# Reciprocal roots of a per-head norm iterated through a PSUM bank, in nine operations instead of eight

### What is the reference?

```python
x = x + _L0_conv_ref(_gn(x), conv_weight, conv_bias, meta_pe)
# _L1_conv_ref(_gn(x), ...), L = 3136, C = 96, 8 heads of 12
xn  = (xs - mu) / jnp.sqrt(var + EPS) * ln_g + ln_b
mid = jax.nn.silu(xn @ fc1_w + fc1_b) @ fc2_w + fc2_b
q, k, v = split_heads(xs @ qkv_w)
q = q / jnp.linalg.norm(q, axis=-1, keepdims=True)
k = k / jnp.linalg.norm(k, axis=-1, keepdims=True)
attn = jnp.einsum('bhld,bhle->bhde', k, v)
o = 0.5 * v + 1.0 / math.pi * jnp.einsum('bhld,bhde->bhle', q, attn)
o = o / jnp.linalg.norm(o, axis=-1, keepdims=True)
x = x + (o + mid) @ proj_w + proj_b
```

### What does the change do?

`roots` works in three parts of one PSUM bank, `p_root`: a constant guess that is written once, the iterate, and a product. The iteration has nine operations in place of eight, arranged so that every one has at most one of its two inputs in SBUF; the last writes `y`, in SBUF, as before. The waits on the readers of `y` move from the first operation to the last. For the rounds behind the slots (`r >= NT`) the same nine operations use an SBUF tile, `y_last`. The bank comes from fc1, which now writes a single bank `p_hid`, so that each fc1 product waits for the silu just before it. At the end `fc1(last, 0)` stands ahead of `fc2(last - 1)`, and one tail projection waits for the last round in the bank.

```diff
-ROOT_OPS = 8
+ROOT_OPS = 9
...
-        seed = sb("seed", [TOK, 3 * KH])
+        y_last = sb("y_last", [TOK, 3 * 3 * KH])
...
+        def root_parts(r, used):
+
+            home = p_root if r < NT else y_last
+            return [home[0:TOK, 3 * KH * i + used.start:3 * KH * i + used.stop] for i in range(3)]
...
             def fc1(n, m):
                 if due(n):
-                    wait(pe, s_silu, HM * n + m - 1)
+                    wait(pe, s_silu, HM * n + m)
                     h, r = slice(128 * m, 128 * m + 128), n % SPLIT_RING
-                    split_product(p_hid[(HM * n + m) % 2][:, 0:TILE], w_1_hi[:, h], w_1_lo[:, h],
+                    split_product(p_hid[:, 0:TILE], w_1_hi[:, h], w_1_lo[:, h],
                                   xn_hi[:, r], xn_lo[:, r]).then_inc(s_fc1, 1)
...
+                    if proj_bank(n) is p_root:
+                        pe.wait_ge(s_newton, newton_done(NT - 1))
...
+            fc1(last, 0)
             for m in range(HM):
                 fc2(last - 1, m)
-            fc1(last, 0)
...
+                    t = y_t[:, used]
+                    seed, y_p, ty = root_parts(r, used)
                     for i in steps:
                         if i == 0:
                             wait(dve, s_ss, sums_done(r))
-                            wait(dve, s_qn, done(r - 1))
-                            wait(dve, s_ohat, queried_before(r - 1 + LAG_QKV))
-                            dve.scalar_tensor_tensor(out=yr.bitcast(I32), in0=part.bitcast(I32), scalar=-0.5, in1=seed[:, used],
+                            wait(dve, s_newton, newton_done(r - 1))
+                            dve.scalar_tensor_tensor(out=y_p.bitcast(I32), in0=part.bitcast(I32), scalar=-0.5, in1=seed,
                                                      op0=ALU.mult, op1=ALU.add).then_inc(s_newton, 1)
                             continue
                         dve.wait_ge(s_newton, N_OPS * r + i)
                         if i in (1, 4):
-                            dve.tensor_tensor(y_t[:, used], yr, yr, ALU.mult).then_inc(s_newton, 1)
+                            dve.tensor_tensor(t, y_p, part, ALU.mult).then_inc(s_newton, 1)
                         elif i in (2, 5):
-                            dve.tensor_tensor(y_t[:, used], y_t[:, used], part, ALU.mult).then_inc(s_newton, 1)
+                            dve.tensor_tensor(t, t, y_p, ALU.mult).then_inc(s_newton, 1)
                         elif i == 3:
-                            dve.scalar_tensor_tensor(out=yr, in0=y_t[:, used], scalar=FIRST_STEP, in1=yr,
+                            dve.scalar_tensor_tensor(out=y_p, in0=t, scalar=FIRST_STEP, in1=y_p,
                                                      op0=ALU.subtract, op1=ALU.mult, reverse0=True).then_inc(s_newton, 1)
                         elif i == 6:
-                            dve.scalar_tensor_tensor(out=y_t[:, used], in0=y_t[:, used], scalar=SECOND_STEP[0], in1=y_t[:, used],
+                            dve.tensor_tensor(ty, t, y_p, ALU.mult).then_inc(s_newton, 1)
+                        elif i == 7:
+                            dve.scalar_tensor_tensor(out=t, in0=t, scalar=SECOND_STEP[0], in1=ty,
                                                      op0=ALU.add, op1=ALU.mult).then_inc(s_newton, 1)
                         else:
-                            dve.scalar_tensor_tensor(out=yr, in0=y_t[:, used], scalar=SECOND_STEP[1], in1=yr,
-                                                     op0=ALU.add, op1=ALU.mult).then_inc(s_newton, 1)
+                            wait(dve, s_qn, done(r - 1))
+                            wait(dve, s_ohat, queried_before(r - 1 + LAG_QKV))
+                            dve.scalar_tensor_tensor(out=yr, in0=y_p, scalar=SECOND_STEP[1], in1=t,
+                                                     op0=ALU.mult, op1=ALU.add).then_inc(s_newton, 1)
...
                 roots(r, (7,))
                 qk_sums(s - LAG_QKV, 0)
+                roots(r, (8,))
```

More of the change, by code:

```diff
@@ L326, in build @@
         gn_b = {k: sb(f"gn_b_{k}", [C, B, 1]) for k in NORMS}
-        p_tok, p_ch, p_qkv0, p_qkv1, p_hid0, p_hid1, p_conv, p_out = [
-            bank(n) for n in ("p_tok", "p_ch", "p_qkv0", "p_qkv1", "p_hid0", "p_hid1", "p_conv", "p_out")]
-        p_qkv, p_hid = [p_qkv0, p_qkv1], [p_hid0, p_hid1]
+        p_tok, p_ch, p_qkv0, p_qkv1, p_hid, p_root, p_conv, p_out = [
+            bank(n) for n in ("p_tok", "p_ch", "p_qkv0", "p_qkv1", "p_hid", "p_root", "p_conv", "p_out")]
+        p_qkv = [p_qkv0, p_qkv1]
         p_a = p_tok[0:C, CH * C:CH * C + C]
+        def root_parts(r, used):
+            home = p_root if r < NT else y_last
+            return [home[0:TOK, 3 * KH * i + used.start:3 * KH * i + used.stop] for i in range(3)]
         s_ident, s_vecs, s_const, s_circ = sem("s_ident"), sem("s_vecs"), sem("s_const"), [sem("s_circ0"), sem("s_circ1")]
@@ L467, in oT_bank @@
             return p_tok if n >= TAIL and n % 2 else p_ch
-        TAIL_PROJ_BANKS = [p_hid0, p_hid1, p_qkv1]
+        TAIL_PROJ_BANKS = [p_hid, p_root, p_qkv1]
         def proj_bank(n):
@@ L482, in finished @@
             return s_fin_tail if by_scalar(n) else s_fin, sum(by_scalar(i) == by_scalar(n) for i in range(n + 1))
-        EARLY_BANKS, LATE_BANKS = [p_conv, p_hid1, p_hid0], [p_conv]
+        EARLY_BANKS, LATE_BANKS = [p_conv, p_root, p_hid], [p_conv]
         def is_early(step):
@@ L872, in _ @@
             dve.memset(xg[:, :, :, :, S:SECOND], 0.0).then_inc(s_memset, 1)
-            for t in (p_conv, p_hid1, p_hid0):
+            for t in (p_conv, p_root, p_hid):
                 dve.memset(t[SECOND - 32:SECOND], 0.0).then_inc(s_memset, 1)
@@ L876, in _ @@
             dve.memset(ss[:], 1.0)
-            dve.memset(seed[:], RSQRT_SEED)
+            dve.memset(y_last[:, 0:3 * KH], RSQRT_SEED)
             dve.memset(a_acc[:], 0.0)
@@ L1075, in _ @@
                 conv_step(step)
+            last_in_root = [step for step in uses if is_early(step) and bank_of[step] is p_root][-1]
+            dve.wait_ge(*emptied(last_in_root))
+            dve.memset(root_parts(0, slice(0, 3 * KH))[0], RSQRT_SEED)
             for s in range(NT):
@@ L1138, in _ @@
             roots(last - 1, (7,))
+            roots(last - 1, (8,))
             mix_sums(qa_2)
@@ L1250, in silu @@
                     wait(act, s_hid_lo[m], n)
-                    nc.scalar.activation(hid[:, m], p_hid[(HM * n + m) % 2][:, 0:TILE], ACT.Silu, bias=b_1[:, m:m + 1]).then_inc(s_silu, 1)
+                    nc.scalar.activation(hid[:, m], p_hid[:, 0:TILE], ACT.Silu, bias=b_1[:, m:m + 1]).then_inc(s_silu, 1)
             def upper_hidden(n, m):
```

### What does the profiler show before the change?

How to read it: one execution, slowest core, us unless ns; L and a number is a source line. 1 busy time by engine, 2 the same in 40 slices (tenths; PEclk the granted TensorE clock), 3 DMA queues, 4 the chain that set the end, 5 groups by cost and what they waited for, 6 DMA issues and landing times.

```text
span 444.1 us, 8603 instructions; the slowest of 8 cores (438.4 to 444.1 us)
## 1 busy us (share of the span) xinstructions
PE 376.8 (85%) x2881; PEld 303.8 (68%) x2881; DVE 357.5 (81%) x917; ACT 267.3 (60%) x607; POOL 244.1 (55%) x330
## 2 busy tenths in 40 slices
PE   7579989989769777976989898989898888888896
PEld 2456778778667666866767776777677677776752
DVE  6376676459788887776798999999979989999896
ACT  1477485368446555545767777777666677775542
POOL 0243130036564755355577777777777777777723
PEclk9676999999678787667998999999989999999999
DMA  8994000000000000000000000030000002000006
GB/s 207 210 192 105 3 4 1 3 1 1 1 1 1 1 1 0 1 0 1 1 1 1 1 1 1 0 110 1 1 1 2 1 17 93 2 1 1 1 1 217
DMA packets 3335, 13.26 MB, mean 30 GB/s; under 512 B 1228, under 2 KB 2316, under 8 KB 2604
## 3 DMA queue, kind: packets, MB, share of 16 engines
q1 hardware_dynamic: 3292, 12.72, 11.6%
HBM read 7.91 MB, written 4.82 MB: 29 GB/s over the span
## 4 chain that ended last, share of the span: by engine, by line
PE 51%; issue 15%; DVE 15%; ACT 9%; POOL 5%; DMA 2%; SPq 1%; POOLq 0%; ACTq 0%; DVEq 0%
PE p_out L674 5%; DVE y L1020 5%; PE p_out L675 4%; PE p_out L676 4%; PE p_tok L660 3%; PE p_ch L555 3%; PE p_qkv L674 3%; PE p_qkv L675 3%; PE p_hid L628 3%; PE p_qkv L676 3%; PE p_hid L674 3%; PE p_hid L676 3%; PE p_hid L675 3%; DMA b<-in_fc_b 2%; PE p_out L721 2%
## 5 line engine op out<-in xcount | busy, mean ns | idle before, releaser
L1244 ACT ACTIVATE first<-p_qkv 112x192 f32<-112x192 f32 x112 | 36.7, 328 | 69.5 <-PE p_qkv L676 67.6
L1385 POOL TENSOR_TENSOR ln_r<-ln_ve,pool_k 112x4 f32<-112x4 f32 x28 | 28.2, 1008 | 69.7 <-DVE ln_ve L983 69.7
L449 POOL TENSOR_TENSOR hid_lo<-hid,hid_hi 128x448 fp32r<-128x448 f32 x55 | 63.5, 1171 | 0.6 <-ACT hid_hi L1258 0.5
L1258 ACT CAST hid_hi<-hid 128x448 fp32r<-128x448 f32 x84 | 48.1, 574 | 25.8 <-PE p_out L676 24.9
L1251 ACT ACTIVATE hid<-p_hid,b 128x448 f32<-128x448 f32 x84 | 53.4, 636 | 11.6 <-PE p_hid L676 9.2
L1394 POOL TENSOR_TENSOR xn_lo<-xn,xn_hi 96x448 fp32r<-96x448 f32 x28 | 31.8, 1136 | 33.5 <-ACT xn_hi L1228 33.5
L674 PE MATMUL p_out<-hid_lo,w_2p_hi 128*96 128x448 f32 x84 | 37.3, 444 | 14.2 <-issue 14.2
L1020 DVE SCALAR_TENSOR_TENSOR y<-ss,seed 112x96 int32<-112x96 int32 (+1 forms) x31 | 44.4, 1434 | 0.7
L660 PE MATMUL p_tok<-const,xs 96*112 96x96 f32 x112 | 16.7, 280 | 29.1 <-DVE a_acc L1047 23.2
L660 PEld LDWEIGHTS p_tok<-const,xs 96*112 96x112 f32 x112 | 11.6, 150 | 42.5 <-issue 42.4
L674 PE MATMUL p_qkv<-w_qkv_lo,xn_hi 96*112 96x288 f32 x112 | 39.3, 351 | 0.4 <-POOL xn_lo L1394 0.4
(11 more groups left out here) (171 smaller groups left out, 1057.1 us busy)
## 6 DMA issues: line engine op xcount, KB each, us to landing
x<-in_x SPq DMA_DIRECT2D x3, 1176.0 KB, 20.4
out<-x SPq DMA_DIRECT2D x3, 1176.0 KB, 6.3
shared<-in_circ SPq DMA_DIRECT2D x2, 1176.0 KB
out<-x SPq DMA_DIRECT2D x7, 168.0 KB, 2.9
x<-in_x SPq DMA_DIRECT2D x3, 336.0 KB, 4.6
hid<-in_fc_w SPq DMA_DIRECT2D x2, 144.0 KB, 5.4
const<-in_consts SPq DMA_DIRECT2D x1, 208.0 KB, 4.6
x<-in_x SPq DMA_DIRECT2D x1, 168.0 KB, 6.5
```

The lines of the kernel that those rows point to most:

```text
L449: ops.tensor_tensor(hid_lo[:, m], hid[:, m], hid_hi[:, m].bitcast(F32), ALU.subtract).then_inc(s_hid_lo[m], 1)
L1244: nc.scalar.activation(sqr[:, k, :], src[0:TOK, 0:2 * C], ACT.Square, scale=ROOT_SCALE)
L1258: nc.scalar.copy(hid_hi[:, m], hid[:, m]).then_inc(s_hid_hi, 1)
```

### What were the times without the change?

| | |
|---|---|
| time, median of 3 | 443.33 us |
| the profiled execution: time, and span of its slowest core | 445.87 us, 444.1 us |
| spans of the 8 cores | 438.4 to 444.1 us |
| TensorE (PE) busy | 376.8 us, 85% |
| VectorE (DVE) busy | 357.5 us, 81% |
| ScalarE (ACT) busy | 267.3 us, 60% |
| GpSimd (POOL) busy | 244.1 us, 55% |
| granted clock of TensorE, mean of the slowest core | 0.912 |
| the stretch 250 to 300 us | PE 44.15, DVE 48.05, ACT 35.11, POOL 36.72 of 50 us |
| the chain that ended last | PE 51%, issue 15%, DVE 15% (5% of the span is line 1020), ACT 9%, POOL 5% |

### Did it help?

Run time went down by 12.5%.

The changed kernel takes 388.7 us (median of 4 runs, 387.0 to 389.39) against 443.54 us for the kernel before: a ratio of 0.875, 95% interval 0.8713 to 0.8787. Where ratios are given, they compare fast executions only: now and then one falls in a slower state of the chip, so a ratio can differ a little from the quotient of the medians.

The account below looks back on a forecast made before the run. In the slots TensorE and VectorE were taken to bound each other, with TensorE able to give back only its waits. Sum: 443.3 - 31 (waits) + 3 (single fc1 bank) + 1 (extra operation behind the slots) = 416 us, range 406 to 430.

Parts of the forecast that it names:

- VectorE waits for GpSimd with two SBUF inputs, and not with one in PSUM: In the roots on VectorE: a PSUM input in every operation takes the first from 1.39 to 0.25 us.
- VectorE's saving of 1.6 us a slot: On VectorE: first operation 1.39 to 0.25 us, two squares down 2 x 0.37, ninth operation costing 0.25; about 1.6 us a slot.
- The wait term: TensorE's waits for the accumulation and before fc2, 1.4 us a slot: four fifths given back, 1.1 us x 28 = 31 us.
- TensorE can give back only its waits: On TensorE in the slots: the kernel gains at most its waits, 32.3 us over some 23 slots, not VectorE's whole saving.
- The 3 us for the single fc1 bank: At each slot's first fc1 product: it waits for the last silu, perhaps 0.1 us a slot, 3 us.
- The 1 us for one more operation in the rounds behind the slots: Behind the slots: the rounds stay in SBUF and get one more operation, about 1 us on the path.
- the two small costs: The single fc1 bank in the slots, 3 us, and the extra operation in the rounds behind them, 1 us.

### Why the prediction found the mechanism and missed the size

The change moves the guess, the iterate and a product of the reciprocal roots to a PSUM bank, at the price of a ninth operation and of fc1's second bank; 416 us were forecast, 406 to 430, and 388.7 us were measured.

**The main cause is that no operation of a slot's roots has two SBUF inputs any more, so VectorE no longer waits inside them for GpSimd.** With the same nine operations and waits but all operands in SBUF the kernel took 450.7 us. The first operation of a round on VectorE fell from 1392 to 259 ns on average. That GpSimd is what these operations wait for was not tried by taking its work away; the traces show it by their times: in the kernel before 59 of the 248 operations of the roots took over 400 ns, and each ended within 0.2 us behind the end of a GpSimd operation, while with an input in PSUM none of 252 took over 264 ns, though GpSimd was at work when 165 of them began. The prediction's step that VectorE waits for GpSimd with two SBUF inputs, and not with one in PSUM, held. The Trainium skill, page "SBUF — State Buffer", section "Who interferes with whom", states that a VectorE instruction with two SBUF inputs contends with a GpSimd instruction that reads SBUF, and that one with at most one SBUF input, outside the modes that use two ports, doesn't. The traces agree: 3.07 us beside running GpSimd work with two SBUF inputs, 0.24 us with one in PSUM.

**VectorE's saving of 1.6 us a slot held, a little small.** Its busy time fell from 357.5 to 307.1 us, and 50.4 us over the 28 slots are 1.8 us each; the three rounds behind the slots stayed in SBUF.

**The wait term held.** TensorE was to give back four fifths of its waits for the accumulation and ahead of fc2, 31 us. Its idle time fell by 32.5 us, from 67.3 to 34.8 us, and nearly all of that lies in the slots (45.5 to 13.5 us from the first transposes of a new tile to the last). By this alone the kernel would have taken 411 us, inside the range.

**What failed was the sentence that TensorE can give back only its waits.** It took TensorE's busy time as fixed. With the same 2881 matmuls it fell by 24.0 us, from 376.8 to 352.8 us. The first operation had taken 3 us in most early slots; TensorE stood idle up to 3.44 us, the granted clock fell, and fc1's matmuls took 0.57 us instead of 0.37 us for part of the slot. From 110 to 240 us the granted clock was 0.79 before and 0.96 after (a mean of stretches at full clock, 2.4 GHz, and at half, 1.2 GHz), and the seventh slot went from 13.9 to 8.2 us (before, its transposes and the next slot's start at 150.49 and 164.34; after, at 135.90 and 144.08). That the wait brings the clock down was shown with the roots untouched: idle matmuls in the wait brought the clock of that stretch from 0.79 to 0.99, left VectorE's 3 us as they were, and the kernel took 429.45 us instead of 442.72 us; its seventh slot took 10.7 us. So in the kernel before the low clock behind the waits cost some 13 us by itself. How much of the 54.8 us hung on the clock in the changed kernel, where the waits go as well, no run measures; the 24.0 us of busy time are the nearest figure. The Trainium skill, page "TensorE: Matmul & The Clock Gate", section "What's actually happening", states that the clock is set, to 1.2 or 2.4 GHz, by how busy TensorE has been recently; those runs agree.

The row for it stood on the page of before: the granted clock in slices, 0.6 to 0.8 from 111 to 211 us. The prediction worked from means over 150 to 430 us, in which 3 us operations of the early slots and shorter ones of the later make 1.39 us, and multiplied 1.1 us by 28, though the slots were not alike.

**The 3 us for the single fc1 bank were not there.** With it alone the kernel took 442.15 us against 443.62 us, and in the changed kernel TensorE is idle 0.0 us ahead of its fc1 products.

**The 1 us for one more operation in the rounds behind the slots can't be seen.** From the last transpose of a scaled tile to the end the kernel before took 43.3 to 43.6 us on its eight cores, and the changed kernel 41.7 or 41.8 us on six of its cores. On the other two, the slowest among them, it took 46.4 and 46.6 us, at a granted clock of 0.88 and 0.89 instead of 0.98 or 0.99: on the slowest the clock was 0.50 from 356.4 to 366.6 us. So what the time lost there, 3.1 us, goes with the clock again, and not with the extra operation. Why it fell on two cores there was not tried. Together the two small costs were put at 4 us, and the range was missed by TensorE's busy time and not by them.

**How the loss is shared.** The profiled execution of each kernel on its slowest core, in us: to the start of the first transposes of a new tile, from there to the start of the last ones, and from there to the end.

| kernel | opening | slots | tail | granted clock in the tail |
|---|---|---|---|---|
| before | 86.6 | 307.8 | 49.7 | 1.00 |
| before, one fc1 bank | 85.9 | 304.6 | 49.7 | 1.00 |
| before, idle matmuls in the wait | 83.5 | 289.2 | 55.2 | 0.90 |
| changed, all of the roots in SBUF | 87.8 | 304.3 | 57.5 | 0.85 |
| changed, only the guess in SBUF | 84.3 | 289.8 | 47.3 | 1.00 |
| changed, only the guess in PSUM | 84.8 | 280.3 | 56.1 | 0.88 |
| changed | 85.7 | 250.0 | 51.9 | 0.90 |

With only the guess in SBUF the kernel took 423.1 us, and with only the guess in PSUM 422.9 us. The times are equal by chance: in the slots the second is 9.5 us ahead, and it loses 8.8 us in the tail. In the slots, against all of the roots in SBUF, the guess alone in PSUM saves 24.0 us, the rest alone 14.5 us, and both together 54.3 us, more than their sum. Moving the first operation clear of GpSimd lets the next two run into it instead (the product by the iterate took 567 ns on average, with everything in SBUF 336 ns), and TensorE's wait goes from the accumulation (27.2 us with only the guess in SBUF, 4.7 us with only the guess in PSUM) to the first fc2 product (2.6 us, then 16.3 us). Half of the change would have brought 20 us, and all of it 54.8.

### What carries over to other kernels?

A VectorE operation whose mean is several times that of its shape elsewhere, on a core where GpSimd is busy, is a candidate for an operand in PSUM; do it for the whole chain, as the wait moves to the next operation with two SBUF inputs. When a change removes a wait of TensorE, price both what the wait takes and what the clock after it takes: read the granted clock by stretch, and compare one matmul shape's duration just behind the wait and further on. Where the wait can't be removed, idle matmuls in it can pay for themselves, as they did here with 13.3 us.

### What did the runs show of the hardware that was not expected?

- VectorE with two SBUF inputs does not get in as soon as the GpSimd operation that it met ends. In the kernel before it waited from 123.85 to 126.92 us across three GpSimd operations that followed each other without a gap. The Trainium skill, page "SBUF — State Buffer", section "🔬 SBUF: two separate sides", states that whichever starts first holds the shared port pair for the whole instruction; here the wait went on through two instructions more.
- Not every GpSimd operation held VectorE up. In the kernel before, the last operation of a round, with two SBUF inputs, began 23 times while GpSimd ran its power of 112x4 elements (`ln_r`, 1.0 us), and took 190 to 260 ns; the 59 long operations met GpSimd operations of 384 or 448 columns.
- GpSimd did not gain: its busy time was 244.1 us before and 247.9 us after. The loss by this contention lay on VectorE's side.
- Adding 141 idle matmuls to the kernel before (2881 to 3022) raised TensorE's busy time by only 4.4 us, to 381.2 us, although they took 34.7 us: the real ones got faster, and the kernel shorter.
